# A two-layer block on 8 cores: query rows taken from the key tiles, attention of the first 128 queries moved ahead, order of work from slot tables, and the causal mask added in VectorE's row maximum

## What was changed

- Each core's keys come in an order of its own: in every group of four tokens the core's own token is first. Every fourth row of a key tile is then an own query row, so the queries' normalised rows are columns of the key tiles' transposes, and the two separate tiles of own rows are no longer normalised and transposed. `lhs_hi` and `lhs_lo` hold four key tiles. The mask is built for the new order.
- Normalisation is applied wholly in `xn` (scale and shift), not partly after the projection.
- The first 128 queries are projected after four key tiles; their attention starts at slot 13, while the other key tiles are still in phase A. Banks of PSUM are assigned anew.
- The slots of all phases' operations stand in tables (`AT`), in place of fixed lags.
- For pieces of the scores on the diagonal, VectorE adds the mask, negates and takes the minimum in one `tensor_tensor_reduce`, in place of a matmul with mask_q on TensorE and a `tensor_reduce`. The mask of the scores by key stays on TensorE.
- Key and value weights arrive in one transfer, and all attention weights are laid out by partition. x_own and wo are loaded at other times. Ten warming matmuls on zeros stand at TensorE's start.

```diff
-TILES = OWN_TILES + KEY_TILES
+ITEMS = OWN_TILES + KEY_TILES
+LHS_RING = KEY_TILES // OWN_TILES
...
+START_B, AFTER_A = 13, 17
+LAG_PV, LAG_OUT_SB, LAG_OUT_PS, LAG_SCALED = 2, 2, 4, 5
+C_EARLY = (38, 40)
+AT = {
+    "stats": (0, 0, 0, 0, 2, 5, 5, 5),
...
+    "projection": (0, 0, 0, 0, 0, 2, 5, 7, 11, 12),
...
+    "piece": (10, 10, 11, 11, 12, 13, 13, 13, 14, 14, 14, 14, 14, 16, 17, 17, 18, 18, 18, 19, 20, 20, 21,
+        21, 21, 23, 23, 24, 24, 27, 27, 27, 27, 29, 30, 30, 31, 32, 32, 32, 34, 36, 39, 39, 39, 39, 41,
+        41),
...
+    "w_full": (37, 46, 46, 50, 52),
+    "w_high": (39, 49, 50, 56, 58),
+    "w_low": (48, 51, 56, 56, 63),
+}
...
+        items_a = [(own, n) for t in range(OWN_TILES)
+                   for own, n in [(False, t * HALF + k) for k in range(HALF)] + [(True, t)]]
+
+        def at(kind, j):
+
+            return [n for n, slot in enumerate(AT[kind]) if slot == j]
...
+        def own_columns(buf, c):
+
+            return buf[:, c * LHS_RING * P:(c + 1) * LHS_RING * P:SHARE]
...
-                    act.activation(xn[j % 2][:], rows_of(own, n), ACT.Identity, bias=neg_mean[:, j:j + 1]
-                                   ).then_inc(a_xn, 1)
+                    act.activation(xn[n % 2][:], rows_of(False, n), ACT.Identity, bias=shift[:, n:n + 1],
+                                   scale=rstd[:, n:n + 1]).then_inc(a_xn, 1)
...
-            for src, at in ((wk_in, 0), (wv_in, KV)):
-                act.dma_start(w_piece(w_raw, False).rearrange("p (c n) -> p c n", c=DC)[:, :, at:at + KV],
-                              src.rearrange("(c p) n -> p c n", p=P)).then_inc(w_dma[False], 16)
+            act.dma_start(w_piece(w_raw, False), wkv_in).then_inc(w_dma[False], 16)
...
             def row_maximum(n):
+                if n == 0:
+                    dve.wait_ge(mask_dma, 32)
...
-                dve.tensor_reduce(maxima_of(u)[:, h:h + 1, c], bank(item_bank("piece", n)).unsqueeze(1), axis=AX_X,
-                                  op=ALU.max, negate=True).then_inc(b_part_max, 1)
+                scores = bank(item_bank("piece", n))
+                if c == unit(u)[0]:
+                    dve.tensor_tensor_reduce(scores, scores, mask_q[:], -1.0, -MASKED, ALU.add, ALU.min,
+                                             maxima_of(u)[:, h:h + 1, c]).then_inc(b_part_max, 1)
+                else:
+                    dve.tensor_reduce(maxima_of(u)[:, h:h + 1, c], scores.unsqueeze(1), axis=AX_X,
+                                      op=ALU.max, negate=True).then_inc(b_part_max, 1)
...
+            pe.wait_ge(warm_set, 1)
+            keep_warm(WARM_START, warm[:, 0:P], warm)
             pe.wait_ge(pool_consts, 14)
...
                 pe.wait_ge(b_qt_sb[u % 2], u // 2 + 1)
                 pe.wait_ge(a_kt_sb, HALF * (c + 1))
-                diagonal = c == qt
-                mm = pe.matmul(dst, q_stack[u][:, h * P:(h + 1) * P],
-                               k_stack[:, g * T + c * BANK:g * T + (c + 1) * BANK], start=True, stop=not diagonal)
-                if diagonal:
-                    mm = pe.matmul(dst, ident_bf[:], mask_q[:], start=False, stop=True)
-                mm.then_inc(b_by_query, 1)
+                pe.matmul(dst, q_stack[u][:, h * P:(h + 1) * P],
+                          k_stack[:, g * T + c * BANK:g * T + (c + 1) * BANK], start=True, stop=True
+                          ).then_inc(b_by_query, 1)
...
-                if j == 0:
-
-                    pe.wait_ge(a_rope, TILES)
-                    for half in b_qt_sb:
-                        pe.wait_ge(half, PAIRS)
-                    pe.wait_ge(a_kt_sb, KEY_TILES)
...
+        keys = (SHARE * np.arange(T // SHARE)[:, None] + np.array([r] + [n for n in range(SHARE) if n != r])).reshape(T)
```

More of the change, by code:

```diff
@@ L85, in block_kernel @@
         xn = [sb(f"xn{r}", D) for r in range(2)]
-        lhs_hi = [sb(f"lhs_hi{r}", D, F32R) for r in range(2)]
-        lhs_lo = [sb(f"lhs_lo{r}", D, F32R) for r in range(2)]
+        lhs_hi, lhs_lo = sb("lhs_hi", LHS_RING * D, F32R), sb("lhs_lo", LHS_RING * D, F32R)
         attn = [sb(f"attn{r}", D) for r in range(OWN_TILES)]
@@ L107, in block_kernel @@
             k_stack = sb("k_stack", KV_HEADS * T, F32R)
-            q_parts = [sb(f"q_parts{r}", 2 * REP * 4 * HD, F32R) for r in range(2)]
+            probs = [sb(f"probs{r}", BANK) for r in range(4)]
+            out_t = [sb(f"out_t{r}", 2 * P) for r in range(2)]
+            inv_sum = sb("inv_sum", REP)
             q_stacks = [sb(f"q_stacks{n}", 2 * REP * P, F32R) for n in range(OWN_TILES * KV_HEADS // 2)]
@@ L122, in block_kernel @@
                 k_parts = [sb(f"k_parts{r}", 4 * KV, F32R) for r in range(2)]
+                q_parts = [sb(f"q_parts{r}", 2 * REP * 4 * HD, F32R) for r in range(2)]
             with ExitStack() as scope_b:
@@ L125, in block_kernel @@
                 wo_hi, wo_lo = sb("wo_hi", DC * D, F32R), sb("wo_lo", DC * D, F32R)
-                with ExitStack() as scope_wo:
-                    wo_raw = in_scope(scope_wo)("wo_raw", DC * D)
+                wo_raw = sb("wo_raw", DC * D)
+                dn_hi = [sb("dn_hi0", 2 * D, F32R)]
                 gu_hi = [sb(f"gu_hi{r}", 4 * D, F32R) for r in range(2)]
                 gu_lo = [sb(f"gu_lo{r}", 4 * D, F32R) for r in range(2)]
[L130 to L133, removed]
+                dn_hi.append(sb("dn_hi1", 2 * D, F32R))
+                dn_lo = [sb(f"dn_lo{r}", 2 * D, F32R) for r in range(2)]
+                xt_hi, xt_lo = q_stacks[:2]
         sb = in_scope(ctx)
@@ L184, in halves, with item_of @@
             return ap.rearrange("p (h a d) -> p h a d", h=n, a=2)
[L187 to L193, removed]
+        HALF = KEY_TILES // OWN_TILES
+        items_a = [(own, n) for t in range(OWN_TILES)
+                   for own, n in [(False, t * HALF + k) for k in range(HALF)] + [(True, t)]]
+        def at(kind, j):
+            return [n for n, slot in enumerate(AT[kind]) if slot == j]
+        def item_of(own, n):
+            return items_a.index((own, n))
         def rows_of(own, n):
@@ L199, in rope_of, with lhs_chunks, lhs_chunk, chunked @@
             return (n if own else OWN_TILES + n) * ROPE_W
+        def lhs_chunks(buf, n, first=0, stop=DC):
+            return buf[:].rearrange("p (c n t) -> p c n t", c=DC, n=LHS_RING)[:, first:stop, n % LHS_RING, :]
+        def lhs_chunk(buf, n, c):
+            return lhs_chunks(buf, n)[:, c, :]
+        def own_columns(buf, c):
+            return buf[:, c * LHS_RING * P:(c + 1) * LHS_RING * P:SHARE]
+        def chunked(ap):
+            return ap.rearrange("p (c t) -> p c t", t=P)
+        def xt_bank(n):
+            return n % 2 if n < HALF else 0
+        def proj_bank(i):
+            return 2 + i % 2 if i <= HALF else 2
+        def kt_bank(n):
+            return 6 + n % 2 if n < HALF else 6
+        def acc_bank(u):
+            return 5 if u < KV_HEADS else 5 + u % 2
+        def qt_bank(u):
+            return (4, 5)[u % 2] if u < KV_HEADS else (0, 2)[u % 2]
+        def last_before(n, bank_of):
+            return max((m + 1 for m in range(n) if bank_of(m) == bank_of(n)), default=0)
         def w_piece(buf, own):
@@ L218, in block_kernel @@
         UNITS = OWN_TILES * KV_HEADS
[L221 to L224, removed]
         PAIRS = UNITS // 2
[L227 to L230, removed]
+        warm = attn[0][:, 0:BANK // 2].bitcast(BF16)
         def unit(u):
@@ L281, in c_groups, with last_piece @@
             return t, range(first, stop), first * P, (stop - first) * P
[L283 to L292, removed]
+        SLOTS = range(1 + max(START_B + c_base[-1] + C_LAST, max(max(slots) for slots in AT.values())))
+        def last_piece(u):
+            return max(n for n, (v, _, _) in enumerate(pieces) if v == u)
         def maxima_of(u):
@@ L332, in wait_item_bank @@
             eng.wait_ge(*place_of[kind, n][1])
[L336 to L343, removed]
+        WARM_START, WARM_NORM, WARM_SPLIT = 10, 14, 6
         def wo_chunk(buf, c):
@@ L382, in load_keys @@
                 sp.dma_start(x_keys[:, n * D:(n + 1) * D], x_keys_in[n * P:(n + 1) * P, :]).then_inc(keys_dma[n], 16)
-            for n in range(BEFORE_OWN):
+            for n in range(2):
                 load_keys(n)
[L386 to L391, removed]
+            sp.dma_start(rope[:].rearrange("p (n c) -> p n c", n=ITEMS),
+                         rope_in.rearrange("(n p) c -> p n c", p=P)).then_inc(rope_dma, 16)
+            for n in range(2, HALF):
+                load_keys(n)
+            sp.dma_start(w_piece(w_raw, True), wq_in).then_inc(w_dma[True], 16)
+            for n in range(HALF, KEY_TILES):
+                load_keys(n)
             sp.dma_start(mask_q[:], mask_q_in.bitcast(BF16)).then_inc(mask_dma, 16)
             sp.dma_start(mask_k[:], mask_k_in.bitcast(BF16)).then_inc(mask_dma, 16)
-            for n in range(BEFORE_OWN, KEY_TILES):
-                load_keys(n)
```

(108 more changed lines are left out.)

338 lines of the change are left out of this document (169 added, 169 removed).

## The computation

```
def _L0_attn_ref(x, wq, wk, wv, wo):
    b, t, d = x.shape
    cos, sin = rope_tables(HD, t)
    q = (x @ wq).reshape(b, t, QH, HD).transpose(0, 2, 1, 3)
    k = (x @ wk).reshape(b, t, KVH, HD).transpose(0, 2, 1, 3)
    v = (x @ wv).reshape(b, t, KVH, HD).transpose(0, 2, 1, 3)
    q = apply_rope(q, cos, sin)
    k = apply_rope(k, cos, sin)
    k, v = jnp.repeat(k, g, axis=1), jnp.repeat(v, g, axis=1)
    attn = jnp.einsum('bhqd,bhkd->bhqk', q, k) / np.sqrt(HD)
    attn = jnp.where(causal_mask, -jnp.inf, attn)
    attn = jax.nn.softmax(attn, axis=-1)
    return jnp.einsum('bhqk,bhkd->bhqd', attn, v).transpose(0, 2, 1, 3).reshape(b, t, d) @ wo

def _L0_ffn_ref(x, ...):
    Wg, Wu, Wd = dequant_nvfp4(gate...), dequant_nvfp4(up...), dequant_nvfp4(down...)
    gate, up = xt @ Wg.T, xt @ Wu.T
    return (gelu_tanh(gate) * up) @ Wd.T

x = x + _L0_attn_ref(_layernorm(x), ...)
x = x + _L0_ffn_ref(_layernorm(x), ...)
```

## Where the time went without the edit

| | |
|---|---|
| median of 2 runs | 283.01 us (282.79 to 283.23) |
| profiled execution, its time | 282.69 us |
| its span (slowest core, core 7) | 280.6 us |
| spans of the cores | 274.1 to 280.6 us |
| PE busy | 253.0 us (90%) |
| PE weight load busy | 200.8 us (72%) |
| DVE busy | 199.6 us (71%) |
| ACT busy | 169.1 us (60%) |
| POOL busy | 173.4 us (62%) |
| chain that ended last | POOL 29%, issue 26%, PE 26%, DVE 10%, ACT 4%, DMA 3% |

### Its profile

How to read it: one execution, slowest core, us unless ns; L and a number is a source line. 1 busy time by engine, 2 the same in 40 slices (tenths; PEclk the granted TensorE clock), 3 DMA queues, 4 the chain that set the end, 5 groups by cost and what they waited for, 6 DMA issues and landing times.

```text
span 280.6 us, 4639 instructions; the slowest of 8 cores (274.1 to 280.6 us)
## 1 busy us (share of the span) xinstructions
PE 253.0 (90%) x1644; PEld 200.8 (72%) x1644; DVE 199.6 (71%) x322; ACT 169.1 (60%) x256; POOL 173.4 (62%) x168
## 2 busy tenths in 40 slices
PE   1297978999979889799799999999999999999995
PEld 1286877655535544355379999999999999999993
DVE  2479555889693599601369999999999999976421
ACT  2477378647551375443267777879777778655330
POOL 6166664215230313530109999999999999999940
PEclk9998899999995999958999999999999999999999
DMA  6996000070000500400033234444223441000001
GB/s 168 297 322 214 6 2 0 2 262 2 0 0 0 147 4 2 152 0 0 2 83 120 105 144 152 149 149 150 105 87 118 145 152 37 2 0 0 2 1 75
DMA packets 10182, 23.59 MB, mean 84 GB/s; under 512 B 2224, under 2 KB 3376, under 8 KB 10160
## 3 DMA queue, kind: packets, MB, share of 16 engines
q1 hardware_dynamic: 9104, 22.78, 24.4%
q10 hardware_dynamic: 1056, 0.52, 0.8%
HBM read 22.77 MB, written 0.52 MB: 83 GB/s over the span
## 4 chain that ended last, share of the span: by engine, by line
POOL 29%; issue 26%; PE 26%; DVE 10%; ACT 4%; DMA 3%; POOLq 1%; ACTq 0%; DVEq 0%
POOL gu_lo L486 13%; PE psum L918 7%; POOL act_lo L534 6%; POOL dn_lo L486 6%; PE psum L1005 5%; PE psum L968 3%; DMA w_raw<-in_wv 3%; PE psum L984 3%; PE psum L971 2%; DVE neg_part L739 1%; PE psum L956 1%; PE psum L1104 1%; POOL q_parts L479 1%; DVE values L767 1%; DVE w_lo L726 1%
## 5 line engine op out<-in xcount | busy, mean ns | idle before, releaser
L486 POOL TENSOR_TENSOR gu_lo<-w,gu_hi 128x1024 fp32r<-128x1024 f32 x32 | 76.5, 2412 | 28.0 <-ACT gu_hi L612 28.0
L918 PE MATMUL psum<-xt_hi,gu_hi 128*128 128x256 f32 x256 | 62.8, 280 | 0.1
L918 PE MATMUL psum<-xt_lo,gu_hi 128*128 128x256 f32 x256 | 62.6, 278 | 0.0
L918 PEld LDWEIGHTS psum<-xt_hi,gu_hi 128*128 128x128 f32 x256 | 48.3, 189 | 1.2 <-DVE xt_lo L859 0.6
L918 PEld LDWEIGHTS psum<-xt_lo,gu_hi 128*128 128x128 f32 x256 | 47.9, 187 | 0.5
L486 POOL TENSOR_TENSOR dn_lo<-w,dn_hi 128x1024 fp32r<-128x1024 f32 x16 | 38.6, 2411 | 7.2 <-ACT dn_hi L612 7.2
L612 ACT ACTIVATE gu_hi<-w 128x1024 fp32r<-128x1024 f32 x32 | 33.8, 1057 | 13.3 <-DVE w L814 11.4
L918 PE MATMUL psum<-xt_hi,gu_lo 128*128 128x256 f32 x256 | 40.2, 279 | 0.0
L628 ACT ACTIVATE probs<-psum 128x512 f32<-128x512 f32 (+1 forms) x40 | 22.1, 551 | 29.1 <-PE psum L989 16.5
L814 DVE TENSOR_TENSOR w<-values,psum 128x1024 f32<-128x1024 fp8e5 x28 | 34.0, 1213 | 2.2 <-POOL gu_lo L486 1.1
L918 PEld LDWEIGHTS psum<-xt_hi,gu_lo 128*128 128x128 f32 x256 | 34.4, 188 | 0.0
(11 more groups left out here) (117 smaller groups left out, 487.0 us busy)
## 6 DMA issues: line engine op xcount, KB each, us to landing
codes<-in_codes SPq DMA_DIRECT2D x16, 768.0 KB, 4.8
gu_s<-in_gu_scales SPq DMA_DIRECT2D x16, 256.0 KB, 2.6
x_keys<-in_x_keys SPq DMA_DIRECT2D x8, 256.0 KB, 8.3
w_raw<-in_wq SPq DMA_DIRECT2D x1, 1024.0 KB, 12.2
wo_raw<-in_wo SPq DMA_DIRECT2D x1, 1024.0 KB, 5.4
x_own<-in_x_own SPq DMA_DIRECT2D x1, 512.0 KB, 10.3
out<-x_own SPq DMA_DIRECT2D x2, 256.0 KB, 2.0
rope<-in_rope SPq DMA_DIRECT2D x1, 320.0 KB, 10.9
```

What stands on the lines that cost most here:

```text
L486: pool.tensor_tensor(low_part_of(q, m), weight_slot(q, m)[:], f32(high_part(q, m)), ALU.subtract).then_inc(w_lo_part, 1)
L918: mm = pe.matmul(dst, lhs(a, c), rhs(b, c), start=k == 0 and c == 0, stop=k == len(passes) - 1 and c == DC - 1)
```

## Timing with the edit

The edit saved 4.2% of the run time.

The changed kernel takes 270.55 us (median of 11 runs, 269.47 to 272.31) against 283.39 us for the kernel before (10 runs); the ratio is 0.9575, 95% interval 0.9535 to 0.9616. That is 12.8 us less, where 17 us were forecast. Ratios leave out the slower executions, in which some cores ran at a lower granted clock than the others, so they can differ a little from the quotient of the medians. The profiled execution took 271.12 us, its span is 269.3 us on core 2, the slowest.

A forecast was written before the change was run, and what follows sets the result against it. TensorE was taken to set the pace from 15 to 143 us, then 16 GpSimd-named groups for an unchanged 138 us. Sum: 283 - 12 (mask matmuls, transposes) - 2 (start) - 3 (early attention) = 266 us, range 259 to 276.

The forecast's parts named there:

- TensorE sets the pace from 15 to 143 us: Ahead of the second layer's groups, TensorE was taken to set the pace, busy 12.5 of 15 to 24.4 of 25 us.
- 12.7 us of mask matmuls, of which 85% with the transposes: On TensorE, 32 mask_q matmuls (12.7 us) and 8 transposes (1.4 us) go, together 14.1 us; 85%, 12 us, counted as saved.
- The fused add and minimum costs about 0.70 us: On VectorE, the fused operation was priced at about 0.70 us against 682 ns for the row maximum, 0.5 us over 32.
- The strongest way to the other side: Fused reduction takes 1.4 us, adds 22 us to VectorE, which then paces the attention; about 290 us; slower given 0.04.
- The start gains 2 us: At the kernel's start, one transfer in place of two and a later x_own were estimated to save 2 us.
- Early attention fills 3 us: Early attention puts work into TensorE's idle 2.7 us between 30 and 50 us and waits on q_parts and k_parts; 3 us.
- The feed-forward layer is untouched, so its 138 us stay: From 143 us on, the second layer's 16 groups, with GpSimd named by the chain, should keep their 138 us.
- Denser work could cost clock: Granted clock was 0.83 from 75 to 95 us, 0.81 from 120 to 143; denser work could cost a microsecond or two, or none.

## Afterwards

### Why the prediction was right in its direction and range, and which steps missed

**The forecast was 266 us (259 to 276), faster; measured 270.55 us, 12.8 us less than before.** Direction and range hold. Of the terms of its sum hardly one had the right size, and the largest gain was not among them; that the sum still came within 5 us is luck, as errors of both signs met.

**The main cause is the denser attention, and the forecast had no term for it.** From the first to the last product with the values, the kernel takes 56.5 us where it took 69.3 us (means over the cores). The feed-forward layer starts 14.2 us earlier, and 12.8 us of that lie there. With the mask put back on TensorE and all else changed, that stage takes 60.8 us. So 8.5 us come from the rest of the change and 4.3 us from the mask. TensorE is busy in the stage for 60.0 us before and for 60.4 us with the mask put back on it (core 0, both at full clock), so the 8.5 us are gaps and clock. TensorE's idle time in the stage falls from 6.3 to 0.4 us, and its time at 1.2 GHz instead of 2.4 GHz from 7.3 us to nothing. The kernel before tells the two apart: its two cores without slow clock in the stage took 66.3 and 66.2 us, its slowest, with 17.1 us of slow clock, 73.4 us. By that about 5.5 us come from the gaps and 3.0 us from the clock (an estimate). That the new slots and banks are what closed the gaps is argued from the edit and not shown: slot tables, bank assignment and the order of keys were not tried apart. The early start of the attention is not what did it: with all attention nine slots later the stage still took 55.8 us. The Trainium skill, "TensorE: Matmul & The Clock Gate", section "HAM oscillation — how this bites in real kernels", says that waits between matmuls, when they are long enough, put TensorE back to its slow clock; the trace agrees in the means above, but not core by core, since cores with the same 6 us of idle time in the stage, no gap over 1.9 us, had anything from 0 to 17.1 us of slow clock.

**"TensorE sets the pace from 15 to 143 us" was said too simply.** TensorE was busy about 90% of the time there, and I took its work for the price. With only the mask moved to VectorE in the old order, the kernel took 283.59 us against 283.35 us: nothing. TensorE was busy 1.9 us less up to the first values product and 1.8 us less from there to the last (means over the cores), and these stages stayed as long, 13.0 and 69.5 us. In the first, VectorE was busy 12.1 of the 13.0 us already, and pays 0.16 us more for each fused operation. In the second, TensorE's idle time rose by 2.0 us and its time at half clock by 3.4 us. The same mask, taken back in the new order, where TensorE has almost no gap, costs 5.4 us (275.91 us). The two parts of the change do not add: 7.4 us without the mask's move, nothing with that move alone, 12.8 us together.

**"12.7 us of mask matmuls, of which 85% with the transposes" was the mis-sized term.** 32 matmuls of 0.398 us are listed as 12.7 us busy, and the forecast took 12 us for them and 1.4 us of transposes. Taking them out returned 5.4 us: 0.23 us for each where TensorE had no gap, 0.10 us where it also waited. The listed lengths overlap, for the next matmul starts 0.03 to 0.04 us after a mask matmul. The same page of the Trainium skill, section "Back-to-back issue gap", says that in a real kernel the distance of matmuls is set by weight load and matmul pipelined together; the trace agrees, as a matmul listed with 0.40 us returned 0.23 us. What the transposes alone were worth was not measured.

**"The fused add and minimum costs about 0.70 us" was right, and incomplete.** It takes 0.701 us. Unforeseen was a second instruction that reads the accumulator out, 0.142 us, 32 times, 4.5 us in all. The strongest way to the other side, a fused operation of 1.4 us, did not come.

**"The start gains 2 us" had the wrong sign.** The first projection starts at 20.4 us where it started at 13.2 us. Key tile 2 is now requested behind the rope tables and lands at 14.4 us, VectorE stands at its statistics, and the new order on TensorE transposes four tiles ahead of the first projection. With tiles 2 and 3 requested ahead of the tables the first projection starts at 16.0 us and the kernel takes 267.40 us, 3.2 us less. Of the 17 - 12.8 = 4.2 us that were missing, this is one part that was measured. What the ten warming matmuls do was not tried.

**"Early attention fills 3 us" was too small.** It hides the first scores behind the second half of the projections. With attention 9 slots later the kernel took 285.20 us, 14.7 us more. That overstates the overlap, since the tail of phase A then stands alone; by the start times about 7 us are the overlap, an estimate. Start and overlap together leave 3.9 us up to the first values product, 1.3 us of it the mask's, where the forecast had 2 + 3 = 5 us.

**"The feed-forward layer is untouched, so its 138 us stay" was wrong.** Its code is untouched, and it went from 137.5 to 140.6 us on every core. TensorE's groups step by 8.55 us in place of 8.35 us, because the tensors were allocated at other addresses. Two unused pads that put its operands back to the same offsets within 256 bytes gave 137.5 us and 8.35 us again, with all else as changed.

**"Denser work could cost clock" did not come in the attention.** The slow clock left that stage and went to the start: 11.7 us ahead of the first projection, where TensorE mostly waits and where there was none. Behind the first projection it fell from 11.7 to 6.1 us; over the whole kernel it rose from 11.7 to 17.8 us.

### What to carry to other kernels

An engine that is 90% busy is not yet the price of its work. Look at whether the gaps beside the work would close or only widen; here the same removal was worth 0 us in an order with gaps and 5.4 us in one without. Price a pipelined matmul by how much later the instructions behind it start with it than without it (0.23 us here), not by its busy time (0.40 us) and not by the distance to the next start alone (0.04 us); and look at the loops that a change of allocation moves, not only at the code it edits.

### What the runs showed of the hardware

- The distance of matmuls in a steady stream depends on where operands lie in SBUF. The change moved the gu and dn weights by 160 bytes within 256, and xt, act and w32 by 128 bytes; 256-column matmuls then came 119.8 ns apart in the mean. With all of them back at their old offsets within 256 bytes they came 116.7 ns apart, as before the change, at the same granted clock of 1.00. With the weights alone 32 bytes further than in the changed kernel it was 118.3 ns. The offsets are worked out from the order and sizes of the allocations. Which pair of operands it is stays open: the pads moved several at once, and the instructions that run beside the matmuls were not varied.
- VectorE's fused add and minimum with an accumulated output is two instructions, 0.70 and 0.14 us, at one operand in PSUM and one in bf16.
- In the loop of the kernel before, the chain named GpSimd (gu_lo, act_lo, dn_lo, 25% together) at a step of 8.35 us, and a 2.4% longer step of the matmuls moved the chain to TensorE. From 150 to 240 us TensorE and GpSimd were both busy all of the 90 us (core 0), so the engine that the chain names does not tell that the other has room.
